# Cross-attention keys spread in four parts, each with its own semaphore, and a new table for the planner

### Which function is being tuned?

```python
def mha(q_in, kv_in, wq, bq, wk, bk, wv, bv, wo, bo):      # 16 heads, dk = 8
    Q, K, V = heads(q_in @ wq + bq), heads(kv_in @ wk + bk), heads(kv_in @ wv + bv)
    probs = softmax(einsum('bhqd,bhkd->bhqk', Q, K) / sqrt(dk))
    return einsum('bhqk,bhkd->bhqd', probs, V) @ wo + bo
# L0: self attention, cross attention (1601 keys), feed-forward, with layer norms
# L1: causal self attention, cross attention (1601 keys), feed-forward
# L2: cross attention (1601 keys), scores * m - (1 - m) * 1e10, then a layer norm
# L3: Q_phi, K_phi = elu(x), elu(ctx); x + Q_phi @ (K_phi^T V) / (Q_phi . sum K_phi), layer norm
```

### Which lines change?

The spread of a job becomes four tasks, one for each quad, with two DMAs each that write the two pairs of that quad. Each quad of each batch element has its own semaphore, and the mask rows have another. A quad's spread waits for the last scores of the same quad of the last cross attention of that batch element, where the whole spread waited for the last quad's; in the planner they are also ordered one after the other. The maxima of a quad wait for that quad's keys alone. The planner's cost of a spread on the DMA engines goes from 15.0 to 4.3 for each quad. Its constants and its table of ranks are replaced, and ranks can now also be given for one quad of a job (the new table holds none of these).

```diff
     if name == "load_soon":
-        return [("sp", 2.5, 2.5), ("bus", 3.0, 3.0), ("dma", 0, DMA_LATENCY)]
+        return [("sp", 2.5, 2.5), ("bus", 5.0, 5.0), ("dma", 0, DMA_LATENCY)]
...
     if name == "kspread":
-        return [("sp", 1.0, 1.0), ("bus", 15.0, 15.0), ("dma", 0, DMA_LATENCY)]
+        return [("sp", 1.0, 1.0), ("bus", 4.3, 4.3), ("dma", 0, DMA_LATENCY)]
...
-NEARLY = 0.12
+NEARLY = 0.05
-U_MX = 1.0
+U_MX = 2
-U_ST = 5.0
+U_ST = 6.0
-U_PV = 5.5
+U_PV = 6.5
...
-CLOSING = 6.2
+CLOSING = -17
-LATER = 2.0
+LATER = 0
-LATER1 = 2.5
+LATER1 = 1
-KEYS_FIRST = -7.5
+KEYS_FIRST = -6
...
-BATCH_LEAD = 0.0
-MX_BACK = -2.5
-HELD_RANK = -9.0
+BATCH_LEAD = 0.5
+MX_BACK = 8.7
+HELD_RANK = -4
-FIRST_LEAD = 9.5
+FIRST_LEAD = 10
 RANK_OF = {
-    ('f0', 1, 0): -7.5, ('f0', 1, 1): -4,
-    ('f1', 1, 0): -1, ('f1', 1, 1): -6.5, ('f1', 3, 0): 3.0, ('f1', 3, 1): 2,
...
+    ('clear', 1, 0): 6.5,
+    ('f1', 1, 1): 21,
...
+    ('mt', 0, 0): 22.5, ('mt', 1, 1): 12.5, ('mt', 2, 0): 50,
+    ('mxt', 1, 1): 40, ('mxt', 3, 0): 4, ('mxt', 3, 1): 2.5, ('mxt', 4, 0): 1, ('mxt', 4, 1): -7.5,
+    ('mx', 0, 0): -7.5, ('mx', 1, 0): -16, ('mx', 1, 1): -6.5, ('mx', 2, 0): -4.5, ('mx', 3, 0): 4.5, ('mx', 3, 1): -20.5,
+    ('mx', 4, 0): -35.5, ('mx', 4, 1): -13.5,
...
 }
...
+BY_QUAD = ("mx", "mxt", "nm", "mt", "st", "pv", "qc")
+def quad_of(t):
+    return t[2] // 2 if t[0] in ("mx", "st") else t[2]
...
     own = RANK_OF.get((name, j.p, j.b), 0)
+    if name in BY_QUAD:
+        own += RANK_OF.get((name, j.p, j.b, quad_of(t)), 0)
...
         if kind(j) == CROSS:
-            add("kspread", j, after=stored + ([last_scores(old)] if old else []))
+            for quad in range(NQUAD):
+                add("kspread", j, quad, after=stored + ([last_scores(old, quad)] if old else []) + ([("kspread", j, quad - 1)] if quad else []))
...
-        return [("qr", j, z)] + ([("kspread", j), ("clear", Job(FIRST_CROSS.p, j.b))] if kind(j) == CROSS else [("kr", j, z)])
+        return [("qr", j, z)] + ([("kspread", j, quad), ("clear", Job(FIRST_CROSS.p, j.b))] if kind(j) == CROSS else [("kr", j, z)])
...
                 elif name == "kspread":
+                    quad = task[2]
+                    pairs = slice(2 * quad, 2 * quad + 2)
                     if same_kind_before(j) is not None:
-                        wait_last_use(sp, same_kind_before(j))
+                        wait_last_use(sp, same_kind_before(j), quad)
                         apart(sp)
-                    wait_apart(sp, k_stored.sem, k_stored.at(j))
+                    if quad == 0:
+                        wait_apart(sp, k_stored.sem, k_stored.at(j))
                     for a in range(2):
-                        sp.dma_start(kx[k, j.b][HALF * a + MAX_ROWS:HALF * a + MASK_ROW, :, :], by_head(kp_d[k, j.b], a))\
-                            .then_inc(k_spread[j.b].sem, 16)
-                    if masked(j):
+                        sp.dma_start(kx[k, j.b][HALF * a + MAX_ROWS:HALF * a + MASK_ROW, pairs, :], by_head(kp_d[k, j.b], a)[:, pairs, :])\
+                            .then_inc(k_spread[j.b, quad].sem, 16)
+                    if masked(j) and quad == 0:
                         wait_apart(sp, amask_stored, 16)
...
-                            elif pair == 0:
-                                pe.wait_ge(k_spread[j.b].sem, k_spread[j.b].at((j, 3 if masked(j) else 1)))
-                                if same_kind_before(j) is None:
+                            else:
+                                pe.wait_ge(k_spread[j.b, pair // 2].sem, k_spread[j.b, pair // 2].at(j))
+                                if pair == 0 and masked(j):
+                                    pe.wait_ge(mask_spread[j.b], 2 * 16)
+                                if pair == 0 and same_kind_before(j) is None:
                                     pe.wait_ge(keys_set[j.b], 2 * 16)
```

More of the change, by code:

```diff
@@ L316 @@
 EXP_HOLD = 0
-BATCH_LEAD = 0.0
-MX_BACK = -2.5
-HELD_RANK = -9.0
+BATCH_LEAD = 0.5
+MX_BACK = 8.7
+HELD_RANK = -4
 EXP_SELF = True
-FIRST_LEAD = 9.5
+FIRST_LEAD = 10
 RANK_OF = {
[3 rows of a table removed]
[L335 to L347, removed]
[3 rows of a table removed]
-    ('tat', 1, 0): 1.5, ('tat', 1, 1): -8, ('tat', 3, 0): 0.5,
-    ('tsu1', 0, 1): 3.5,
-    ('vproj', 3, 0): 1, ('vproj', 4, 0): 3.0, ('vproj', 4, 1): -8.0,
-}
+    ('clear', 1, 0): 6.5,
+    ('f1', 1, 1): 21,
+    ('kproj', 1, 1): -4,
+    ('kr', 2, 0): -1.5,
+    ('ksplit', 0, 0): 2, ('ksplit', 2, 0): -16, ('ksplit', 2, 1): -8,
+    ('lnC', 1, 0): -6.5,
+    ('load_ctxn', 4, 0): 1,
+    ('mt', 0, 0): 22.5, ('mt', 1, 1): 12.5, ('mt', 2, 0): 50,
+    ('mxt', 1, 1): 40, ('mxt', 3, 0): 4, ('mxt', 3, 1): 2.5, ('mxt', 4, 0): 1, ('mxt', 4, 1): -7.5,
[6 rows of a table added]
+    ('qproj', 3, 0): 8, ('qproj', 4, 0): 2.5,
+    ('qr', 0, 1): 5, ('qr', 2, 0): 7,
+    ('st', 0, 0): -8.5, ('st', 2, 1): 8.5, ('st', 3, 0): 15, ('st', 3, 1): -5,
+    ('tT', 0, 0): 22.5,
+    ('tsu0', 3, 0): 7.5,
+    ('tsu1', 3, 0): 5,
+    ('vproj', 1, 1): -35.5, ('vproj', 4, 1): -5.5,
+}
+BY_QUAD = ("mx", "mxt", "nm", "mt", "st", "pv", "qc")
+def quad_of(t):
+    return t[2] // 2 if t[0] in ("mx", "st") else t[2]
 @lru_cache(None)
@@ L511, in prepare_keys, with last_scores @@
             last = [add("vproj", j, c, after=last)]
-    def last_scores(j):
-        return ("st",) + score_steps(j, NQUAD - 1)[-1]
+    def last_scores(j, quad=NQUAD - 1):
+        return ("st",) + score_steps(j, quad)[-1]
     def last_values(j):
@@ L556, in make_plan @@
             waiting[t].append(("turn", Job(min(t[1].p, 2), 0)))
-    add("load_rest", Job(1, B - 1), after=[("kspread", Job(1, B - 1))])
+    add("load_rest", Job(1, B - 1), after=[("kspread", Job(1, B - 1), NQUAD - 1)])
     for t in waiting:
@@ L561, in make_plan @@
             waiting[t].append(("load_rest", Job(1, B - 1)))
-    add("amask", Job(MASKED, 0), after=[("kspread", Job(1, B - 1)), ("load_mask", Job(0, B - 1))])
+    add("amask", Job(MASKED, 0), after=[("kspread", Job(1, B - 1), NQUAD - 1), ("load_mask", Job(0, B - 1))])
     add("load_mask", Job(0, B - 1), after=[("load_rest", Job(1, B - 1)), ("tsu1", Job(0, B - 1))])
@@ L979, in build @@
         k_stored = Signal(sem("k_stored"), key_jobs[CROSS], 16 * 3)
-        k_spread = [Signal(sem(f"k_spread{b}"), [(j, n) for j in key_jobs[CROSS] if j.b == b for n in range(4 if masked(j) else 2)], 16)
-                    for b in range(B)]
+        k_spread = {(b, quad): Signal(sem(f"k_spread{b}{quad}"), [j for j in key_jobs[CROSS] if j.b == b], 2 * 16)
+                    for b in range(B) for quad in range(NQUAD)}
+        mask_spread = [sem(f"mask_spread{b}") for b in range(B)]
         quads = [a[1:] for a in tasks("nm", on="pool")]
@@ L1069, in prev_job, with wait_last_use @@
             return prev_in(post_jobs, j)
-        def wait_last_use(eng, j):
-            eng.wait_ge(scores_ready.sem, scores_ready.at(score_steps(j, NQUAD - 1)[-1]))
+        def wait_last_use(eng, j, quad=NQUAD - 1):
+            eng.wait_ge(scores_ready.sem, scores_ready.at(score_steps(j, quad)[-1]))
         def wait_quad_maxima(eng, j, quad):
@@ L1229, in _ @@
                             sp.dma_start(kx[k, j.b][HALF * a + MASK_ROW:HALF * a + ALL_ROWS, :, :],
-                                         amask_d[j.b].unsqueeze(1).to_broadcast([3, NPAIR, SK])).then_inc(k_spread[j.b].sem, 16)
+                                         amask_d[j.b].unsqueeze(1).to_broadcast([3, NPAIR, SK])).then_inc(mask_spread[j.b], 16)
                 elif name == "out":
```

### Where does the old version spend its time?

How to read it: one execution, slowest core, us unless ns; L and a number is a source line. 1 busy time by engine, 2 the same in 40 slices (tenths; PEclk the granted TensorE clock), 3 DMA queues, 4 the chain that set the end, 5 groups by cost and what they waited for, 6 DMA issues and landing times.

```text
span 645.6 us, 16221 instructions; the slowest of 8 cores (636.9 to 645.6 us)
## 1 busy us (share of the span) xinstructions
PE 564.9 (88%) x6382; PEld 263.5 (41%) x6382; DVE 503.4 (78%) x1032; ACT 466.1 (72%) x642; POOL 147.1 (23%) x310
## 2 busy tenths in 40 slices
PE   6876859999988998988998998999998998889982
PEld 4533423333544444344444433454353634333421
DVE  6964788998778795796779789968986797999804
ACT  5766436889765988756776876778886787778990
POOL 4622400274213400001010450102701331000000
PEclk9988967999997999898899988999998999999997
DMA  4678699000791500076001047502359010000000
GB/s 106 160 145 101 137 162 249 4 3 2 183 128 48 155 3 1 1 102 105 1 2 53 3 153 102 63 2 103 137 90 135 9 52 2 2 2 2 2 10 9
DMA packets 16963, 44.06 MB, mean 68 GB/s; under 512 B 946, under 2 KB 6068, under 8 KB 16758
## 3 DMA queue, kind: packets, MB, share of 16 engines
q1 hardware_dynamic: 16856, 43.00, 33.4%
q0 software_dynamic: 32, 0.02, 0.0%
HBM read 27.67 MB, written 15.04 MB: 66 GB/s over the span
## 4 chain that ended last, share of the span: by engine, by line
PE 58%; DVE 27%; issue 8%; ACT 7%; POOL 0%; DVEq 0%; POOLq 0%; ACTq 0%
PE out_bank L1321 19%; DVE part_max L1693 18%; PE work L1393 11%; PE work L1302 8%; ACT probs L1526 6%; PE work L1348 3%; PE work L1368 3%; PE work L1373 2%; DVE neg_max L1700 2%; PE work L1439 1%; PE work L1466 1%; PE work L1432 1%; PE work L1473 1%; PE work L1333 1%; PE work L1480 1%
## 5 line engine op out<-in xcount | busy, mean ns | idle before, releaser
L1693 DVE TENSOR_REDUCE part_max<-work 128x1 f32<-128x512 f32 x576 | 360.3, 684 | 55.2 <-PE work L1393 53.7
L1526 ACT ACTIVATE probs<-work 128x1024 f32<-128x1024 f32 (+2 forms) x344 | 333.0, 1019 | 79.8 <-PE work L1302 74.1
L1321 PE MATMUL out_bank<-probs,vx 128*9 128x256 f32 (+2 forms) x2752 | 189.1, 390 | 1.3 <-ACT probs L1526 1.2
L1393 PE MATMUL work<-kx,qx 51*128 51x512 bf16 (+5 forms) x928 | 159.0, 331 | 7.9 <-DVE part_max L1693 3.4
L1302 PE MATMUL work<-qx,kx 51*128 51x256 bf16 (+3 forms) x1312 | 121.3, 278 | 28.8 <-ACT probs L1526 8.9
L1393 PEld LDWEIGHTS work<-kx,qx 51*128 51x128 bf16 (+1 forms) x928 | 46.6, 95 | 111.5 <-issue 58.0
L1321 PEld LDWEIGHTS out_bank<-probs,vx 128*9 128x9 f32 (+1 forms) x2752 | 59.1, 91 | 78.9 <-issue 40.9
L1302 PEld LDWEIGHTS work<-qx,kx 51*128 51x128 bf16 (+3 forms) x1312 | 53.5, 97 | 87.4 <-issue 26.2
L1911 POOL CAST max_part<-neg_max 128x8 bf16<-128x8 f32 x40 | 9.7, 242 | 275.1 <-DVE neg_max L1707 225.2
L1542 ACT CAST qx<-work 3x512 bf16<-3x512 f32 x80 | 45.8, 573 | 15.5 <-PE work L1432 14.4
L1952 POOL TENSOR_TENSOR rstd<-var_eps,half_neg 128x2 f32<-128x2 f32 x16 | 11.7, 731 | 126.4 <-DVE var_eps L1779 126.4
(11 more groups left out here) (150 smaller groups left out, 503.5 us busy)
## 6 DMA issues: line engine op xcount, KB each, us to landing
kx<-k_parts SPq DMA_DIRECT2D x12, 1200.8 KB
k_parts<-k_part SPq DMA_DIRECT2D x6, 1200.8 KB, 7.8
ctx_n<-in_ctxT_dram SPq DMA_DIRECT2D x6, 800.5 KB, 9.7
k_parts<-k_part SPq DMA_DIRECT2D x6, 800.5 KB, 7.9
k_parts<-k_part SPq DMA_DIRECT2D x6, 400.2 KB, 8.2
w_rest<-in_w_rest_dram SPq DMA_DIRECT2D x2, 930.0 KB, 24.0
phi<-in_mask_dram SPq DMA_DIRECT2D x2, 800.5 KB, 5.6
ctx_n<-in_ctx_dram SPq DMA_DIRECT2D x2, 768.0 KB
```

The lines of the kernel that those rows point to most:

```text
L1321: last = nc.tensor.matmul(out_bank[HEAD_SUMS * h4:HEAD_SUMS * h4 + VW, seen], vx[k, j.b][0:m, tl, 4 * quad + h4, :], probs[0:m, slot, a, p ...
L1393: return nc.tensor.matmul(o_, qx[j.b][half, pair, 128 * i:128 * i + 128], kx[k, j.b][half, pair, at:at + n], start=start, stop=stop, tile_ ...
L1526: nc.scalar.activation(prob, score, ACT.Exp).then_inc(probs_ready.sem, 1)
L1693: nc.vector.tensor_reduce(part_max[:, slot - 2, h4, i, c:c + 1], s[:], AX_X, ALU.max).then_inc(free, 1)
```

### How long did it take before?

| | |
|---|---|
| median of 3 runs | 648.71 us (646.22 to 652.28) |
| profiled execution | 647.42 us, span of its slowest core 645.6 us |
| spans of the 8 cores | 636.9 to 645.6 us |
| TensorE matmul busy | 564.9 us, 88% of the span |
| VectorE busy | 503.4 us, 78% |
| ScalarE busy | 466.1 us, 72% |
| GpSimd busy | 147.1 us, 23% |
| mean granted TensorE clock of the slowest core | 0.943 |
| DMA | 44.06 MB, mean 68 GB/s |
| chain of waits, by engine | TensorE 58%, VectorE 27%, issue 8%, ScalarE 7% |
| the six spreads are issued at | 40.25, 84.41, 172.55, 276.34, 390.49, 474.58 us |
| DMA share of time, 55 to 60 and 60 to 65 us | 1.07 and 0.21 |
| VectorE busy from 80 to 100 us | 17.85 us |
| first maxima of a cross attention on TensorE | 68.77 us |

### What happened to the run time?

Change in run time: -2.6%.

The kernel after takes 633.37 us (median of 4 runs), the kernel before beside it 650.5 us: the ratio is 0.974, 95% interval 0.9699 to 0.9781, so about 17 us are gained. The two medians still hold one disturbed run each; the ratio leaves these out.

What follows compares the result with a forecast made beforehand. It took TensorE to bound the kernel (58% of the chain of waits, VectorE 27%). 649 us less 6 for keys quad by quad, less 3.5 for the freer order, made about 639 us, range 627 to 652.

Steps and rivals of the forecast that it cites:

- Nothing is gained at the first spread: First maxima behind spread one: they wait for query rows copied from 66.68 us, used at 68.77; gain nothing.
- a hazard that the change might repeat: A hole like TensorE's 4.54 us at 60.24, with full DMA and ragged end: 657 us; slower by over 1%, chance 0.15.
- Keys quad by quad: Behind the other four spreads, keys usable by quad cut TensorE's idle time: 6 us counted of 7.8.
- The early release of late spreads: SyncE waited 76.9 us for old scores; late spreads can begin tens of microseconds earlier, mostly off the path.
- four short stretches under spreads: Worst stretches behind the other four spreads: TensorE idle 3.1, 1.6, 1.2 and 1.9 us, 6 us of it counted as gain.
- The new order: Elsewhere, from 280 to 500 us: freer order with new table wins back 3 or 4 of TensorE's 18.1 open us.
- Bytes stay equal: Spread transfers: the change adds transfers but moves the same bytes.
- about 0.6 us of issue each: Added spread transfers: about 0.6 us of issue each, on a queue that mostly waits.
- A first quad in 5 us: Spread's DMA: a first quad may land after about a quarter of some 20 us, 5 us.

### Why was the prediction half right?

The main cause of the measured gain is that each spread of keys is cut into transfers of 300 KB, not that keys become usable quad by quad. Under two transfers of 1200 KB queued together TensorE stood still, most likely without instructions: on the slowest core of the kernel before 4.54 us until 60 us, 1.84 us until 301.6 and 1.92 us until 495.5. With nothing changed but the transfers' size, one release and one wait kept, the kernel took 637.64 us with the order of work of the kernel before (the old order) and 634.89 us with that of the kernel after (the new order), where the complete change takes 633.37 us and the kernel before 650.5 us.

- **Direction and range.** The forecast was 639 us, 10 us less than before; measured are 633.37 us, 17 us less. The way was right and the time in the range, but that is in good part luck: the largest term of the sum, 6 us for keys that come quad by quad, was not there, and a gain that the sum put at nothing took its place.
- **"Nothing is gained at the first spread" was the step that failed.** I argued from the first maxima: they start at 68.77 us, 8 us behind the keys, and wait for query rows copied from 66.68 us. That chain is right, but I did not follow it back. The query projection had itself been held by the 4.54 us hole under the spread. With small transfers alone, in the old order, it starts at 56.67 in place of 60.99 us, and the lead behind the first spread is 4.7 us.
- **The hole was seen and put on the wrong side.** It stood in the prediction as a hazard that the change might repeat. It was the cost that the change takes away. The hole splits a task of four matmuls into two and two, and no semaphore is awaited there. In the kernel before no packet of the instruction queue q8 moves from 37 to 56.5 us; one moves between 56.5 and 59 us, and TensorE goes on at 60.24.
- **Keys quad by quad: 6 us forecast, within noise measured.** With small transfers, finer waits and releases took the old order from 637.64 to 636.08 us and the new order from 634.89 to 633.37 us, less than the intervals. The early release of late spreads did take place and bought nothing that can be told from noise: in the old order the fourth spread then began at 219.67 us, where with one release it began at 270.48 us. I had read TensorE's idle time in four short stretches under spreads, 7.8 us together, as the price of late keys. But no wait of TensorE for a spread's DMA stands in the profile of the kernel before. Most of the 3.1 us from 190 us is a wait for VectorE's layer norm; the 1.6 us from 285 us are waits for VectorE and ScalarE, and stay with small transfers (TensorE is busy 3.39 of 5 us in the same stretch of work there too); and of the 1.9 us from 490 us 1.4 us lie in the hole that ends at 495.5 us.
- **The new order: 3 or 4 us forecast.** With small transfers and one wait it took the time from 637.64 to 634.89 us, so the size was about right, though 2.7 us is inside the intervals. Given the full quad spread it took it from 636.08 to 633.37 us, or by the ratios, 0.9825 and 0.974, some 5 us, and there the intervals do not overlap. But it hangs on the small transfers. The same new order with whole spreads takes 658.13 us, 1.5% more than before, with holes of 4.07, 3.31, 3.31 and 5.20 us in TensorE on its slowest core and a granted clock of 0.50 to 0.56 behind three of them. The new table planned with whole spreads takes 680.35 us.
- **"Bytes stay equal", and about 0.6 us of issue each.** Both hold: 44.06 MB as before, and eight issues of a spread take about 4 us of SyncE. What was missing is a term for what the same bytes cost TensorE while they move in two large transfers.
- **A first quad in 5 us.** The small transfers landed 7.6 us from their issue; nothing hung on it.

That TensorE waits for instructions, and that q8 is the queue that brings them, is inferred from where the holes stand, the late packets and their going when transfers are cut or queued one at a time; no run changed the fetches alone. The Trainium skill, "Runtime: NRT & Kernel Launch", section "Instruction fetch mechanics", says that each sequencer fetches its next page by a DMA queue of its own in blocks of 16 KiB, at a cost that is mostly hidden. The trace agrees on the block (0.85 MB in 52 packets, 16.3 KB each) and, after the change, on the cost; under whole spreads the measurement decides otherwise, with 4.54 us in one hole. The Trainium skill, "DMA: Bandwidth & Descriptors", section "Queues, rings and completion order", says that a DMA engine turns from one queue to the next only when it has drained a packet, which can hold many descriptors. That fits holes that go when transfers are smaller, but no run here shows such a packet's bounds. If the packets of a whole transfer are as long when it is alone, whole transfers one at a time should delay a fetch by it too; they took 650.4 us in the new order, where two at once took 658.13 us, and left no hole. How the delay comes about inside the DMA engines stays open.

### What carries over to other kernels?

An idle time of the busiest engine put down to issue, in the middle of a task without a wait, is a cost with a cause: look whether a large transfer is under way and whether an instruction queue's packet comes just before the engine goes on. Not every idle time put down to issue is of this kind: the kernel before has, on its slowest core, one of 3.23 us until 42.00 us, in front of a task that reads what GpSimd writes until 41.9 us, and with small transfers it is still 3.06 us. Cutting a large transfer into smaller ones may be worth more than the finer waits that it allows, so time the cut by itself before the waits get the credit. A planner's table is tuned to one set of costs: here the new order of work was 0.4% better than the old one with small transfers (634.89 against 637.64 us) and 1.5% worse with large ones (658.13 against some 648 us).

### What was not expected of the hardware?

The spread's rate depends on how it is cut. In the new order, with one release and one wait for each spread, the stretches under the first spread are, first with two transfers at once, then with eight, then with two in turn (at the start the stretch in us, at the end the granted clock, the DMA share and GB/s):

```profile
46.00:52.00 6.00, 5.37 (x62) 2.84 (x64) 4.63 (x12) 5.37 (x9) 0.80 (x4) 1.00 1.05 135
```

```profile
49.00:55.00 6.00, 5.42 (x60) 2.53 (x56) 4.30 (x12) 5.62 (x11) 1.76 (x8) 1.00 1.06 170
```

```profile
48.00:54.00 6.00, 5.08 (x54) 2.31 (x52) 4.50 (x13) 5.62 (x10) 2.01 (x7) 1.00 0.77 91
```

With the DMA engines full in both cases, 135 GB/s become 170 GB/s for the same bytes in eight transfers. One large transfer alone moves 91 GB/s at a share of 0.77, and that is where no hole occurs though it takes longer. I had taken a spread's time as given by its bytes.
